# Four graph layers on eight cores: layer 2 multiplies by the adjacency first, with a new order of all steps

**Profile.** The page is one execution under the profiler, slowest core; times in us unless marked ns, Lnnn a source line. Parts: engine busy times, 40 slices in busy tenths (PEclk is TensorE's granted clock), DMA queues, the critical chain, the costliest instruction groups (busy, mean ns, idle before and its releaser), DMA issues.

```text
span 148.0 us, 3336 instructions; the slowest of 8 cores (146.4 to 148.0 us)
## 1 busy us (share of the span) xinstructions
PE 129.7 (88%) x1108; PEld 115.8 (78%) x1108; DVE 122.8 (83%) x427; ACT 92.5 (63%) x252; POOL 66.1 (45%) x110
## 2 busy tenths in 40 slices
PE   0069998899599899989999999999999999999960
PEld 0048997799398769677789867898999999999950
DVE  1359879989979899996997989969887879978893
ACT  3054577446229998899969968994172844565500
POOL 1049496988482134616061031415205393761480
PEclk9999999999959999999999999999999999999997
DMA  5799974540000000000000000000000000002023
GB/s 95 194 280 324 263 185 111 104 41 5 0 0 7 0 0 4 4 0 0 4 0 0 9 0 0 4 0 0 4 0 0 0 0 7 0 0 71 4 88 124
DMA packets 8304, 7.16 MB, mean 48 GB/s; under 512 B 1504, under 2 KB 8160, under 8 KB 8288
## 3 DMA queue, kind: packets, MB, share of 16 engines
q1 hardware_dynamic: 8288, 6.95, 18.1%
HBM read 5.90 MB, written 1.05 MB: 47 GB/s over the span
## 4 chain that ended last, share of the span: by engine, by line
PE 64%; DVE 12%; ACT 8%; POOL 5%; DMA 5%; issue 3%; SPq 1%; POOLq 1%; DVEq 0%; ACTq 0%
PE work L822 39%; PE work L808 12%; PE work L894 5%; DMA heads<-in_L_gnn_W_v 5%; PE work L909 5%; ACT heads L476 3%; DVE heads L547 2%; POOL rows L363 2%; PE work L917 1%; DVE x_odd L574 1%; POOL spare L391 1%; POOL left_hl L424 1%; POOL adj_hl L413 1%; DVE w_prob L665 1%; PE work L835 1%
## 5 line engine op out<-in xcount | busy, mean ns | idle before, releaser
L476 ACT ACTIVATE heads<-heads,s_neg 128x256 f32<-128x256 f32 x64 | 31.7, 502 | 4.9 <-POOL s_neg L381 4.9
L703 DVE CUSTOM_DVE_ANT_0 heads<-work,adj_n 128x256 f32<-128x256 f32 x64 | 23.4, 417 | 2.3 <-PE work L894 2.3
L386 POOL TENSOR_TENSOR rstd<-var_eps,half 128x2 f32<-128x2 f32 x16 | 11.6, 725 | 30.4 <-DVE var_eps L631 30.4
L822 PE MATMUL work<-w_v,xt_hl 128*128 128x384 f32 (+1 forms) x96 | 20.1, 351 | 1.1 <-ACT xt_hl L445 0.9
L822 PE MATMUL work<-left_hl,adj_hl 128*128 128x256 f32 (+1 forms) x144 | 20.6, 289 | 0.0
L822 PE MATMUL work<-w_h,xt_hl 128*128 128x256 f32 (+1 forms) x144 | 20.4, 286 | 0.0
L808 PE MATMUL work<-ident,heads 128*128 128x128 f32 x128 | 18.5, 276 | 0.6 <-ACT heads L476 0.4
L822 PEld LDWEIGHTS work<-left_hl,adj_hl 128*128 128x128 f32 x144 | 18.3, 189 | 0.8 <-issue 0.4
L822 PEld LDWEIGHTS work<-w_h,xt_hl 128*128 128x128 f32 x144 | 18.2, 189 | 0.6 <-issue 0.4
L822 PEld LDWEIGHTS work<-w_v,xt_hl 128*128 128x128 f32 x96 | 16.5, 217 | 1.9 <-issue 1.3
L808 PEld LDWEIGHTS work<-ident,heads 128*128 128x128 f32 x128 | 14.0, 140 | 3.2 <-issue 1.5
(11 more groups left out here) (133 smaller groups left out, 285.1 us busy)
## 6 DMA issues: line engine op xcount, KB each, us to landing
x_even<-in_x SPq DMA_DIRECT2D x4, 256.0 KB, 6.9
adj_n<-in_adj SPq DMA_DIRECT2D x4, 256.0 KB, 7.9
heads<-in_L_gnn_Wk SPq DMA_DIRECT2D x4, 256.0 KB, 8.0
out_x<-x_even SPq DMA_DIRECT2D x8, 128.0 KB, 1.7
edge_rows<-in_L_gnn_bk SPq DMA_DIRECT2D x3, 128.0 KB, 8.8
heads<-in_L_gnn_W_v SPq DMA_DIRECT2D x1, 256.0 KB, 7.4
heads<-in_L_gnn_Wo SPq DMA_DIRECT2D x1, 256.0 KB, 7.8
heads<-in_L_gnn_Wq SPq DMA_DIRECT2D x1, 256.0 KB, 8.9
```

The costliest lines, as they stand in the source:

```text
L386: nc.gpsimd.tensor_tensor(rstd[:, g, n], var_eps[:, g, n], half[:, :], ALU.pow)\
L476: last = nc.scalar.activation(row_slot(g, h)[:, at], row_slot(g, h)[:, at], ACT.Exp, bias=s_neg[:, g, h, r:r + 1], accum_out=s_sum[:, g, r ...
L703: last = nc.vector.tensor_tensor_reduce(row_slot(g, h)[:, r * N:(r + 1) * N], scores_ps(g, h)[:, r * N:(r + 1) * N], adj_n[:, g, r, :], SC ...
L822: last = nc.tensor.matmul(dst[:, r], lhs(p, k, r), rhs(q, k, r), start=begins, stop=ends)
```

**Timings so far.**

| what | us |
|---|---|
| median of 3 runs | 149.56 (149.08 to 149.72) |
| the profiled execution: its own time | 149.82 |
| the profiled execution: span of its slowest core | 148.0 (cores 146.4 to 148.0) |
| busy in that span: PE (TensorE's products) | 129.7 (88%) |
| DVE (VectorE) | 122.8 (83%) |
| ACT (ScalarE) | 92.5 (63%) |
| POOL (GpSimd) | 66.1 (45%) |
| share of PE in the chain of waits that ended last | 64% |
| PE busy from 90 to 120 us | 30.00 of 30 |
| PE busy from 0 to 12 us | 3.29 of 12 |
| PE busy from 142 us to the end | 0.87 of 6 |

**Reference program.**

```python
ln = lambda x: (x - mean(x)) / sqrt(var(x) + 1e-5)        # over the last axis
# layer 0
h = maximum(ln(x), 0); q, k = split(h @ W_qk.T); v = h @ W_v0.T
w = softmax(sum((q @ k.T) / 8 * adj, -1), axis=nodes);  x = x + w * v
# layer 1: 8 heads of 32
h = maximum(ln(x), 0); q, k, v = h @ Wq.T + bq, h @ Wk.T + bk, h @ Wv.T + bv
x = x + concat(softmax((q @ k.T) * 32**-0.5 * (adj + adj)) @ v) @ Wo.T + bo
# layer 2
h = maximum(ln(x), 0)
x = x + (adj @ (h @ W2 + b2)) / adj.sum(-1)
# layer 3
X = maximum(ln(x), 0); Xw = X @ Wv + bv
e = leaky_relu((Xw @ aw[:d])[:, None, :] + (Xw @ aw[d:])[:, :, None] + ab, 0.2)
A = adj * exp(e); T = A / (A.sum(-1) + 1e-12)
x = x + relu(X @ Wk[0] + (T @ X) @ Wk[1] + (T @ (T @ X)) @ Wk[2] + bk[0] + bk[1] + bk[2])
```

**Change tried.** Layer 2 is computed as (adj @ h) @ W2 in place of adj @ (h @ W2). The product with the adjacency (`u2_mm`, `u2_ml`) takes h in its rows as the stationary factor and gives u transposed, as the product with W2 needs it. So `turn2`, `xt2_hi` and `xt2_lo` go, and `h_hi`, `h_lo` (the relu and the split, from SBUF) and `u_hi`, `u_lo` take the place of these and of `h2_hi`, `h2_lo`.

Also: GpSimd adds eps and negates the mean; `norm` can be done by ScalarE, which does 8 of the 16; 20 transposes of the identity into an unused bank go ahead of TensorE's first step; the loads of the bias columns are issued from ScalarE's queue, at its start; `edge_dots` comes in three parts, later, with other scratch space; `c_hi`, `alpha_hi` and `y1_hi` can be done by VectorE. `DUE`, `OWNER` and `FIRST_BANK` are new throughout. The diff, cut:

```diff
--- before
+++ after
...
-    "load_wqk": (0,), "load_x": (55, 275, 715, 935), "load_adj": (825, 165, 495, 1375),
...
-    "v1_mm": (2833, 3219, 4614, 5849), "q1": (2854, 3655, 4686, 6903), "v1_ml": (2970, 3360, 4883, 5986),
...
-    "y1_ml": (10683, 11009, 12132, 12294), "a_inv": (10751, 11122, 12202, 12362), "y1": (10876, 11232, 12256, 12416),
-    "y1_hi": (10967, 11323, 12396, 12507), "xw0": (11020, 11379, 12348, 12560), "y1_lo": (11034, 11390, 12495, 12574),
...
+    "load_bqk": (0,), "load_w": (1, 625, 974, 896, 1052, 1364, 2442, 1208, 2800), "load_x": (115, 230, 740, 1130),
+    "load_adj": (510, 345, 818, 1286), "stats0": (384, 499, 1009, 1429), "load_wqk": (460,),
...
+    "v1_mm": (2858, 3161, 3698, 4240), "orow": (2974,), "x1_bias": (3868, 3037, 3658, 3176),
...
+    "edge_dots": (4115, 4252, 4381), "context": (4448, 5073, 6054, 6201, 6826, 7456, 8214, 8962),
...
+    "y1_mm": (9466, 10537, 11583, 11871), "y1_ml": (10255, 10729, 11727, 12016),
+    "a_inv": (10324, 10798, 11797, 12097), "y1": (10410, 10838, 11857, 12136), "y1_hi": (10502, 10930, 11996, 12228),
+    "xw0": (10555, 10929, 12037, 12348), "y1_lo": (10570, 11028, 12042, 12296),
...
-    "adj_t": "SSSS", "norm0": "VGGG", "adj_hi": "SSSS", "adj_lo": "VGVG", "split_hi": "SSSVVSSSS",
-    "split_lo": "VGVGGGVGG", "qk0": "SSSS", "norm1": "GGVG", "k1": "SVSS", "q1": "SSVS", "x1_bias": "GGGG",
-    "v1": "SSVS", "pt": "VSVVSSVSSVSVSSSSVSSVSSVVSVSSSSSS", "s_wide": "GGVV", "r": "VSSS", "c_lo": "GGGV",
-    "x2_bias": "VVGV", "norm2": "VVVG", "norm3": "VVGG", "xw1": "VSVV", "alpha": "VGVV", "alpha_lo": "GVGV",
-    "xw0": "SVSS", "y1_lo": "GGVG", "xw0_bias": "VGGG",
+    "norm0": "VSSS", "split_hi": "SSVSSVSVV", "adj_t": "VSSV", "split_lo": "VVGVGVGGG", "adj_hi": "SSSS",
+    "adj_lo": "GGGG", "qk0": "VSVS", "norm1": "SVSG", "k1": "SSVV", "q1": "SSSV", "x1_bias": "VGVG", "v1": "VVSV",
+    "pt": "SVVSSSSSVVVSSSVSSVSVVVSSSSSSVVSS", "s_wide": "GGVV", "r": "SSSS", "c_hi": "VSSV", "c_lo": "GGGV",
+    "x2_bias": "GGVG", "norm2": "SSVG", "norm3": "GGSV", "xw1": "SVSS", "alpha": "VVGV", "alpha_hi": "VVSV",
+    "alpha_lo": "GGGG", "y1_hi": "SVVS", "xw0": "SSVS", "y1_lo": "GVGG", "xw0_bias": "GGGV",
 }
...
-        products = [p_cols[:, n // 2, n % 2 * D:(n % 2 + 1) * D] for n in range(6)]
+        products = [v_rows[:, G - 1, n] for n in range(2)]
...
-                if step == "load_bqk":
-                    for n, src in enumerate((b_q1, b_k1, b_v1)):
-                        sp.dma_start(bias_col[:, n, :], src.rearrange("(k p) -> p k", p=P),
-                                     allow_slow_non_contiguous=True).then_inc(s_bias_cols, 16)
...
+            made = [0]
+
+            def then(ins):
+                made[0] += 1
+                ins.then_inc(s_pool_made, 1)
+                pool.wait_ge(s_pool_made, made[0])
...
-                        nc.gpsimd.tensor_tensor(rstd[:, g, n], var_eps[:, g, n], half[:, :], ALU.pow)\
-                            .then_inc(signal(step, g), 1)
+                        owner = owned(f"norm{n}", g)
+                        if owner in "GS":
+                            nc.gpsimd.tensor_scalar(mean_neg[:, g, n], moments[:, g, n, :, 0], -1.0, 0.0, ALU.mult, ALU.add)
+                        then(nc.gpsimd.tensor_scalar(var_eps[:, g, n], moments[:, g, n, :, 1], 1.0, EPS, ALU.mult, ALU.add))
+                        last = nc.gpsimd.tensor_tensor(rstd[:, g, n], var_eps[:, g, n], half[:, :], ALU.pow)
+                        if owner == "S":
+                            then(last)
+                            last = nc.gpsimd.tensor_tensor(mean_rstd[:, g, n], mean_neg[:, g, n], rstd[:, g, n], ALU.mult)
+                        last.then_inc(signal(step, g), 1)
...
+                if step == "load_bqk":
+                    for n, src in enumerate((b_q1, b_k1, b_v1)):
+                        act.dma_start(bias_col[:, n, :], src.rearrange("(k p) -> p k", p=P),
+                                      allow_slow_non_contiguous=True).then_inc(s_bias_cols, 16)
...
+                    if step == f"norm{n}":
+                        act.wait_ge(*done(f"rstd{n}", g))
+                        for r in range(NT):
+                            last = nc.scalar.activation(x_norm(g)[:, r, :], x_in(n, g)[:, r, :], ACT.Identity,
+                                                        bias=mean_rstd[:, g, n, r:r + 1], scale=rstd[:, g, n, r:r + 1])
+                        last.then_inc(signal(step, g), 1)
...
-                if step == "h2_hi":
-                    act.wait_ge(*done("h2_ml", g))
-                    nc.scalar.activation(left_hl[:, g, 0, :, 0:D], halves("h2_mm", g, D), ACT.Copy)\
+                if step == "h_hi":
+                    act.wait_ge(*done("norm2", g))
+                    nc.scalar.activation(left_hl[:, g, 0, :, 0:D], x_norm(g), ACT.Relu).then_inc(signal(step, g), 1)
+                if step == "u_hi":
+                    act.wait_ge(*done("u2_ml", g))
+                    nc.scalar.activation(xt_hl[:, g, 0], halves("u2_mm", g, N), ACT.Copy)\
...
-                        then(last)
-                        if owned(f"norm{n}", g) == "G":
-                            nc.vector.tensor_scalar(mean_neg[:, g, n], moments[:, g, n, :, 0], -1.0, None, ALU.mult)
-                        nc.vector.tensor_scalar(var_eps[:, g, n], moments[:, g, n, :, 1], EPS, None, ALU.add)\
-                            .then_inc(signal(step, g), 1)
...
-                if step == "h2_lo":
-                    dve.wait_ge(*done("h2_hi", g))
-                    nc.vector.tensor_tensor(left_hl[:, g, 1, :, 0:D], halves("h2_mm", g, D),
-                                            left_hl[:, g, 0, :, 0:D].bitcast(F32), ALU.subtract).then_inc(signal(step, g), 1)
+                if step == "h_lo":
+                    dve.wait_ge(*done("h_hi", g))
+                    nc.vector.scalar_tensor_tensor(
+                        out=left_hl[:, g, 1, :, 0:D], in0=x_norm(g), scalar=0.0,
+                        in1=left_hl[:, g, 0, :, 0:D].bitcast(F32), op0=ALU.max, op1=ALU.subtract)\
+                        .then_inc(signal(step, g), 1)
+                if step == "u_lo":
+                    dve.wait_ge(*done("u_hi", g))
+                    nc.vector.tensor_tensor(xt_hl[:, g, 1], halves("u2_mm", g, N), xt_hl[:, g, 0].bitcast(F32),
+                                            ALU.subtract).then_inc(signal(step, g), 1)
...
+            quiet = max(range(BANKS), key=lambda b: min(n for n, s in enumerate(PLAN) if b in [m[0] for m in banks_of(*s[1:])]))
+
+            def idle(times):
+                for _ in range(times):
+                    nc.tensor.transpose(work[:, quiet, 0:P], ident[:, :], ident[:, :])
+
...
+                if step in ON_TENSOR:
+                    if taken < len(IDLE):
+                        idle(IDLE[taken])
+                    taken += 1
...
+                if step == "u2_mm":
+                    pe.wait_ge(*done("adj_lo", g))
+                    pe.wait_ge(*done("h_hi", g))
+                    by_cols("u2_mm", g, left_hl[:, g], adj_hl[:, g], LEFT_FIRST[0], True).then_inc(signal(step, g), 1)
+                if step == "u2_ml":
+                    pe.wait_ge(*done("h_lo", g))
+                    by_cols("u2_mm", g, left_hl[:, g], adj_hl[:, g], LEFT_FIRST[1], False).then_inc(signal(step, g), 1)
                 if step == "x3_mm":
-                    pe.wait_ge(*done("adj_lo", g))
-                    pe.wait_ge(*done("h2_hi", g))
-                    by_rows("x3_mm", g, adj_hl[:, g], left_hl[:, g], RIGHT_FIRST[0], True, D).then_inc(signal(step, g), 1)
+                    pe.wait_ge(*done("split_lo", 5))
+                    pe.wait_ge(*done("u_hi", g))
+                    by_rows("x3_mm", g, xt_hl[:, g], w_hl["n2"], LEFT_FIRST[0], True, D).then_inc(signal(step, g), 1)
                 if step == "x3_ml":
```

More of the change, by code:

```diff
@@ L50 @@
[L50 to L55, removed]
[3 rows of a table removed]
@@ L82 @@
-    "x_out": (12607, 12759, 11754, 12062, 12725, 12876, 12949, 12983),
-    "store": (12653, 12816, 11800, 12108, 12771, 12922, 12995, 13040), "hid_m1": (12579, 11873, 12719, 12787),
+    "load_bqk": (0,), "load_w": (1, 625, 974, 896, 1052, 1364, 2442, 1208, 2800), "load_x": (115, 230, 740, 1130),
+    "load_adj": (510, 345, 818, 1286), "stats0": (384, 499, 1009, 1429), "load_wqk": (460,),
+    "moments0": (463, 578, 1136, 1530), "rstd0": (493, 666, 1235, 1589), "norm0": (601, 960, 1373, 1702),
@@ new lines @@
+    "adj_turn": (784, 614, 1089, 2086), "split_hi": (674, 908, 1335, 1207, 1321, 2398, 2742, 1555, 3625),
[4 rows of a table added]
+    "near_mm": (1351, 1571, 2004, 2521), "load_edge": (1442,), "w_own": (1494, 1694, 2116, 2657),
+    "w_all": (1549, 1799, 2275, 2836), "w_max": (1592, 1855, 2338, 2881), "w_exp": (1638, 1901, 2408, 2928),
[7 rows of a table added]
+    "scores": (3049, 3586, 4336, 4918, 5714, 6347, 7063, 7922),
```

(90 more changed lines are left out.)

19 lines of the change are left out of this document (removed), and 65 rows, old and new, of tables (DUE, FIRST_BANK, FREED_BY).

**Outcome.** Run time went down by 2.8%.

The changed kernel took 145.79 us (median of 4 runs) against 149.64 us before (4 runs): the ratio is 0.9723, with a 95% interval of 0.967 to 0.9776, so about 4.1 us less. (The median counts one run of 155.68 us, with one die at a lower clock, which the ratio leaves out.) In the profiled execution (146.14 us) the spans of the cores were 140.0 to 144.3 us, where before they were 146.4 to 148.0.

The account below looks back on a forecast made before the run. TensorE was taken to bound the kernel from about 60 to 133 us. Gains of 1.8, 1.0, 1.0 and 0.5 us sum to 4.3, less 0.5 for new waits: 149.6 - 3.8 = 145.8 us, range 142.9 to 148.9.

Parts of the forecast that it names:

- it had room: ScalarE gets eight norms, two activations each; it was taken to have room, with no time counted for them.
- The transposes: Layer 2 loses four transposes a graph, 0.44 us for four, so 1.8 us of PE over four graphs, nearly all on the path.
- The start: Idle transposes run while PE would wait for first data, so first products run at the later rate; 1.0 us counted.
- The middle: PE's 1.7 us wait for o_row and 1.7 us lost on products after it; dot products move behind o_row; 1.0 us counted.
- The low clock behind the wait: Right after the o_row wait, 24 products take 4.56 us where 12 take 1.44 us later: 1.7 us lost besides.
- The tail: Last bias add moves from GpSimd to VectorE, 0.9 us less; alpha_lo on GpSimd takes some back; 0.5 us counted.
- alpha_lo on GpSimd: In the tail, the last alpha_lo moves to GpSimd and takes back some 0.6 us, partly hidden.
- New waits: A rearranged order loses some of the summed gain to new waits, say 0.5 us.
- GpSimd's longer chain of eps, negation and power: GpSimd's rstd gets longer by one to three small operations, hidden by the other graphs.

**Why the prediction was right on the time, and wrong on what gave it.**

The forecast was 145.8 us with 142.9 to 148.9, and the kernel took 145.8 us, a ratio of 0.9723. The sum came out, but most of its terms did not: that they add up to the right time is luck. Measured is the stretch from the first product of layer 0's neighbour sums to the end, 128.4 us before and 123.7 after in the mean of the cores.

**The main cause.** The gain comes from the new order of the steps with its owners, and the largest part of it that a run shows is that ScalarE does eight of the sixteen layer norms: 3.3 us of the stretch, and about 1.2 us ahead of it. The prediction counted these norms as nothing ("it had room") and took the new order as a loss of 0.5 us. Four parts of the change (layer 2 without transposes, the edge dot products late, eps on GpSimd, the last bias add on VectorE) in the old order took 149.46 us, a ratio of 0.998. The changed kernel with nothing undone but ScalarE's eight norms, given to GpSimd, took 149.16 us, a ratio of 0.9978, with the stretch at 126.8 in place of 123.5 us. That is not the old sharing, as GpSimd then has 12 norms where it had 9 before, and its stretch is still 1.6 us shorter than before, which the later start takes back.

The reason is not a faster norm: a half of one takes 590 to 595 ns on ScalarE, 394 to 476 on VectorE and 554 in the median on GpSimd. It is the queue. Behind 20 us PE's waits sum to 5.2 us on one core with the norms on GpSimd, and to 1.8 us in the changed kernel. The longest, 1.36 us at 121.5 us, is for a norm that stands behind a step of 1.29 us of another graph; 1.5 us (0.4 in the changed kernel) are for ScalarE's relu of h, which had to wait for GpSimd's norms; and 1.1 us (none in the changed kernel) are for the residual sum of layer 0 on VectorE. That one is late because the two-element scaling of the softmax weights ahead of it grows from 318 to 930 ns in the mean, as it ends with the GpSimd instruction beside it; from 20 to 50 us GpSimd is busy for 25.6 of 30 us with these norms and for 20 without. This agrees with the Trainium skill, page "SBUF — State Buffer", section "Who interferes with whom": a VectorE instruction that uses both of its port pairs, as a tensor_scalar can, shares one of them with GpSimd, and the one that comes second is blocked for the other's whole instruction. The Trainium skill, page "Trainium Architecture — The Big Picture", section "The five engines, in one table", has GpSimd at half of VectorE's speed on elementwise work; here the same half of a norm takes 1.2 and 1.4 times as long (554 over 476 and over 394 ns), and the measurement decides.

**The transposes, foretold at 1.8 us.** They were worth 1.2 us in the new order (16 put back: stretch 124.7 against 123.5) and 0.5 us in the old one (149.04 us, ratio 0.996). The price of four was read rightly, but not all of a product's time is gained where PE then comes sooner to a step that is not ready: in the new order 0.44 us of it turned into a wait at 116 us for the layer norm of the third graph of layer 3 on ScalarE, a wait that is not there with the transposes put back.

**The start, foretold at 1.0 us through the idle transposes.** This step failed. They ended 2.7 to 6.3 us before the first adjacency landed, the first eight products behind them took 1.83 to 2.91 us and without them 1.81 to 2.90, and without them the kernel took 146.2 us, which cannot be told from 145.8. The slowest core even lost: its first product of the neighbour sums began at 20.86 us, where the latest before was 19.34. The loads had been taken as unchanged, but the weights and the small packets of the bias columns now go ahead, and the first adjacency landed at up to 11.72 us in place of 7.72. With the bias columns loaded late it landed by 9.07 (in the mean at 8.45 us, against 10.14 in the changed kernel and 7.33 before), so they are the larger part of the delay; that the order of the weights is the rest was not tried. Yet the kernel took 150.8 us, as a product that the new order puts early waited for them, 1.2 to 8.2 us by core.

**The middle, foretold at 1.0 us through the wait for o_row.** The wait was real, 1.73 to 1.75 us on all eight cores, and it went away. But alone it gave little that lasted: with only the dot products moved the kernel took 148.86 us, 0.6 us less, and the stretch stayed at 128.5 us. PE gained 1.8 us from 30 to 40 us and lost 1.6 us from 50 to 60. The low clock behind the wait (granted 0.60 and 0.54 from 40 to 44 us), counted at 1.7 us on the core that was read, was on that core alone of the eight, and on none in the changed kernel. In the changed kernel the middle did gain, 2.6 us of PE's work between 20 and 50 us on a core that started level, and kept it. VectorE's total load does not explain it: with eps and the negation put back on it, 3.5 us more of VectorE's time, the stretch was 123.4 us and the ratio 0.9679.

**The tail, foretold at 0.5 us.** With the last bias add back on GpSimd the stretch grew by 0.7 us, against 0.9 counted for it alone; the 0.6 us taken off for alpha_lo on GpSimd was not tried. In all PE's idle time behind 133 us fell by 1.4 us; what gave the rest of this was not tried.

**New waits, foretold at 0.5 us.** Two new ones are PE's 0.44 us for the norm of the third graph and 0.37 us for the relu of h, both on ScalarE. GpSimd's longer chain of eps, negation and power, taken as hidden by the other graphs, is not hidden at the first of these: its four operations, 1.4 us, stand in the chain of waits, and with eps and the negation back on VectorE that wait was 0.18 us. The larger loss was not in the sum: the spans of the cores now spread over 4.3 us in place of 1.6, and the time goes by the slowest, so that 5.1 us in the mean became 3.7 us in the profiled execution.

What stays open: the norms on ScalarE in the old order were not tried, so it is not shown how far they would carry it without the new sequence, nor were they tried on VectorE in the new one. The new sequence and the new banks were never undone by themselves. The undone parts (3.3, 1.2 and 0.7 us) add to more than the 4.7 us that the stretch gained; each was taken out of an order that was made with it, and such prices do not add.

**What to carry to other kernels.**

- A wait on the path tells what is gained if it alone goes and nothing stands behind it. Before counting it, look at where the moved work goes: here it went to 48 to 54 us, where VectorE was already busy for over 9 of 10 us, and 1.8 us gained became 1.6 lost.
- Where every engine runs a fixed order, a part of a change can be worth nothing by itself. Ask which engine each step queues on, and count what stands ahead of it, rather than how long the step takes.
- Where the time goes by the slowest of several cores, look at the landings of the first loads on all of them, and measure from a point behind them. Spans differed by 4 us here, and the stretch by 0.1 on most cores.

**What the runs showed of the hardware that was not expected.**

- A VectorE operation of 128x2 takes 0.23 us three times of four in the changed kernel, and with the norms on GpSimd 0.97 or 1.22 us, where it ends within 0.03 us of a GpSimd instruction of 1.3 us that began before it.
- Four of the six edge dot products took 954 ns each on the mean at their old place, 416 at their new one in the changed kernel and 418 to 424 at the new place in the old order: the same operation on the same factors, with other scratch space; at the old place GpSimd was busy beside them (7.07 of the 10 us from 30 to 40). What of this is GpSimd and what the scratch space was not tried.
- Twenty transposes and a pause of 2.7 to 6.3 us behind them left next to nothing: the next four ran in 0.66 us only on the core with the 2.70 us pause, and in 1.11 to 1.12 on the others. The pause alone does not tell: in other runs with the same start four transposes took 0.66 us behind 2.88 us, and 1.12 us behind 2.66 and 2.85 us.
